# Text lookup beside the MLPs, centered patch weights, and a time mix that adds on TensorE

### What does this kernel compute?

```python
# image tokens: 4x4 patches @ pe_w.T + pe_b, then a layer norm over 64 channels
# text tokens: sum of 18 table rows (one for each n-gram size), scaled by 1/19
# time mix, one step of the scan over T = 3136 + 77 tokens:
no = jnp.maximum(o, u + kt)
a = jnp.exp(o - no)
b = jnp.exp(u + kt - no)
y = (a * p + b * vt) / (a * q + b)
no2 = jnp.maximum(w + o, kt)
a2 = jnp.exp(w + o - no2)
b2 = jnp.exp(kt - no2)
return ((a2 * p + b2 * vt, a2 * q + b2, no2), y)
# then a layer norm of y, a gate by sigmoid(r), a projection, and the residual
```

### What does the change do?

The patch weights and bias are multiplied by the centering matrix once, so that the embedding's matmul yields centered values; the matmul that centered them and the copy between are gone, the gain and shift move from ScalarE to VectorE, and a loop body holds sixteen strips instead of eight. The text's table rows are gathered in the MLPs (six columns in the first, five in the second), and a stage of its own behind each MLP reduces, transposes and places them. In time mix the sums of the denominator and of the numerator are made by two accumulating matmuls with the identity each; ScalarE evacuates the values and applies the gain; the variances share one PSUM bank, and the gate's and the output's matmul another; the order of operations on TensorE, ScalarE and VectorE changes.

```diff
...
+        self.ids = sb("txt_ids", [TXT_P, TXT_COLS, SIZES], U32)
...
-        conv, sq, logv, rstd, normed = (sb("pe_" + n, [P, 2, N]) for n in "conv sq logv rstd normed".split())
...
-        pconv, pcen, pvar, pt = ps("pconv", 512), ps("pcen", 4, 512), ps("pvar", 2, 512), ps("txt_pt", 512)
...
+        pconv, pvar = ps("pconv", 4, 512), ps("pvar", 2, 512)
+        pw, pb = ps("pw", 512), ps("pb", 512)
...
-        @block.gpsimd
-        def _(gp):
-            for n in range(NC):
-                for s in range(SIZES):
-                    gp.indirect_dma_start(out=rows[:, n, s, :], out_offset=None, in_=kit.d["tables"],
-                                          in_offset=bass.IndirectOffsetOnAxis(ap=ids[:, n, s:s + 1], axis=0),
-                                          ).then_inc(gathered[n], 16)
...
+            nc.tensor.matmul(pw[0:32, 0:P], wt[:, :], kit.center[:, :], start=True, stop=True).then_inc(fold_mm, 1)
+            nc.tensor.matmul(pb[:, 0:1], kit.center[:, :], kit.col("pe_b"), start=True, stop=True).then_inc(fold_mm, 1)
+            pe.wait_ge(fold_out, 2)
+            with pe.Fori(0, PAIRS // 2) as t:
...
+                        pe.wait_ge(normed_out, at(t, S, s - 3))
+                        nc.tensor.matmul(pconv[:, s % 4, 0:N], w[:, :],
+                                         patches[:, s // HALF % 2, (s % HALF) * N:(s % HALF + 1) * N],
...
-                        nc.tensor.matmul(pcen[:, c % 4, 0:N], kit.center[:, :], conv[:, c % 2, :],
-                                         start=True, stop=True).then_inc(cen_mm, 1)
...
+                        nc.scalar.activation(sq[:, s % 2, :], pconv[:, s % 4, 0:N], ACT.Square,
+                                             bias=bias[:, :]).then_inc(sq_out, 1)
...
+                        nc.vector.scalar_tensor_tensor(out=normed[:, c % 2, :], in0=pconv[:, c % 4, 0:N], scalar=bias[:, :],
+                                                       in1=rstd[:, c % 2, :], op0=ALU.add, op1=ALU.mult).then_inc(normed_out, 1)
...
+                        nc.vector.tensor_scalar(kit.stream[:, bass.ds(2 * t + s // K, 1), s % K * N:(s % K + 1) * N],
+                                                normed[:, s % 2, :].unsqueeze(1), kit.col("pe_ng"), kit.col("pe_nb"),
+                                                ALU.mult, ALU.add).then_inc(stream_out, 1)
...
+def mlp_and_text(kit, layer):
+
+
+
+    columns = (range(0, 6), range(6, TXT_COLS))[layer]
+    with kit.nc.sbuf_tensor(f"txt_rows{layer}", [TXT_P, len(columns), SIZES, C], F32) as rows:
+        mlp(kit, layer, rows, columns)
+        kit.clear()
+        place_text(kit, layer, rows, columns)
...
+def place_text(kit, layer, rows, columns):
+    nc = kit.nc
...
+            for g, group in enumerate(groups):
...
+            for batch in range(B):
+                a, z = max(batch * NTXT, low), min(batch * NTXT + NTXT, high)
+                if a < z:
+                    half = slice(C * (batch % 2), C * (batch % 2) + C)
+                    t = NIMG + a - batch * NTXT
+                    nc.scalar.activation(kit.stream[half, batch // 2, t:t + z - a], turned[half, a - low:z - low],
+                                         ACT.Copy).then_inc(text_out, 1)
...
+            for n in range(many):
+                dve.wait_ge(kit.gathered[first + n], 16 * SIZES)
...
+        @block.gpsimd
+        def _(gp):
+            for k, n in enumerate(columns):
+                for i in range(SIZES):
+                    gp.indirect_dma_start(out=rows[:, k, i, :], out_offset=None, in_=kit.d["tables"],
+                                          in_offset=bass.IndirectOffsetOnAxis(ap=kit.ids[:, n, i:i + 1], axis=0),
+                                          ).then_inc(kit.gathered[n], 16)
...
-        pcen, pvar, pk, pv, pr, pcen2, pvar2, pout = (
+        pcen, pvar, pk, pv, pcen2, pden, pnum, prout = (
...
-                for i, (bank, used, done) in enumerate(((pk, key_out, k_mm), (pv, val_out, v_mm), (pr, er_out, r_mm))):
-                    free(used, c, 1)
-                    nc.tensor.matmul(bank[:, 0:N], weights[:, i, :], h[:, :], start=True, stop=True).then_inc(done, 1)
+                free(key_out, c, 1)
+                nc.tensor.matmul(pk[:, 0:N], weights[:, 0, :], h[:, :], start=True, stop=True).then_inc(k_mm, 1)
+                free(val_out, c, 1)
+                nc.tensor.matmul(pv[:, 0:N], weights[:, 1, :], h[:, :], start=True, stop=True).then_inc(v_mm, 1)
+                free(er_out, c, 1)
+                pe.wait_ge(stream_out, at(p, K, c - 3))
+                nc.tensor.matmul(prout[:, 0:N], weights[:, 2, :], h[:, :], start=True, stop=True).then_inc(r_mm, 1)
+
+            def sum_denom(p, c, ready, free):
+
+                ready(b1_out, c)
+                ready(da_out, c)
+                free(logden_out, c, 1)
+                nc.tensor.matmul(pden[:, 0:N], kit.ident[:, :], ex[:, c % 2, 3, :], start=True, stop=False)
+                nc.tensor.matmul(pden[:, 0:N], kit.ident[:, :], da[:, :], start=False, stop=True).then_inc(denom_mm, 1)
+
+            def sum_numer(p, c, ready, free):
+
+                ready(nb_out, c)
+                free(y_out, c, 1)
+                nc.tensor.matmul(pnum[:, 0:N], kit.ident[:, :], nb[:, :], start=True, stop=False)
+                ready(na_out, c)
+                nc.tensor.matmul(pnum[:, 0:N], kit.ident[:, :], na[:, :], start=False, stop=True).then_inc(numer_mm, 1)
 
...
+                pe.wait_ge(logv_out, at(p, K, within(p, c + 4)))
+                nc.tensor.matmul(pvar[:, 0:N], kit.average[:, :], sq2[:, :], start=True, stop=True).then_inc(var2_mm, 1)
...
-            steps(pe, (0, center), (3, center_y), (0, variance), (3, variance_y), (0, project), (4, output))
+                pe.wait_ge(er_out, at(p, K, within(p, c + 4)))
+                nc.tensor.matmul(prout[:, 0:N], weights[:, 3, :], gated[:, :], start=True, stop=True).then_inc(out_mm, 1)
...
+            steps(pe, (0, center), (3, center_y), (0, variance), (2, sum_denom), (3, variance_y), (2, sum_numer), (4, output),
+                  (0, project))
...
+                ready(v_mm, c)
+                free(nb_out, c, 3)
+                nc.scalar.activation(val[:, lane3[c], :], pv[:, 0:N], ACT.Copy).then_inc(val_out, 1)
...
-                ready(denom_out, c)
-                nc.scalar.activation(denom[:, :], denom[:, :], ACT.Ln).then_inc(logden_out, 1)
+                ready(denom_mm, c)
+                free(recip_out, c, 1)
+                nc.scalar.activation(logden[:, :], pden[:, 0:N], ACT.Ln).then_inc(logden_out, 1)
...
+            def gain(p, c, ready, free):
+                ready(yn_out, c)
+                free(gated_out, c, 1)
+                nc.scalar.activation(ya[:, :], yn[:, :], ACT.Identity, bias=kit.col("ln_b"),
+                                     scale=kit.col("ln_w")).then_inc(ya_out, 1)
...
             steps(act, (0, square), (2, output_exponentials), (3, square_y), (0, deviation), (1, state_exponentials),
-                  (3, deviation_y), (2, reciprocal), (0, projected))
+                  (2, reciprocal), (3, deviation_y), (3, gain), (0, projected))
...
-            def denominator(p, c, ready, free):
-                ready(da_out, c)
-                ready(b1_out, c)
-                free(recip_out, c, 1)
-                nc.vector.tensor_tensor(denom[:, :], da[:, :], ex[:, c % 2, 3, :], ALU.add).then_inc(denom_out, 1)
...
-                nc.vector.tensor_tensor(numer[:, :], na[:, :], nb[:, :], ALU.add).then_inc(numer_out, 1)
...
+                nc.vector.tensor_tensor(y[:, c % 2, :], pnum[:, 0:N], recip[:, :], ALU.mult).then_inc(y_out, 1)
...
-            def gain(p, c, ready, free):
-                ready(yn_out, c)
-                free(gated_out, c, 1)
-                nc.vector.tensor_scalar(ya[:, :], yn[:, :], kit.col("ln_w"), kit.col("ln_b"),
-                                        ALU.mult, ALU.add).then_inc(ya_out, 1)
...
-            def value(p, c, ready, free):
-                ready(v_mm, c)
-                free(nb_out, c, 3)
-                nc.vector.tensor_copy(val[:, lane3[c], :], pv[:, 0:N]).then_inc(val_out, 1)
...
-            steps(dve, (1, maxima), (2, states), (0, project), (2, denominator), (3, norm_y), (3, gain), (0, value), (2, quotient),
-                  (4, output))
...
+            steps(dve, (1, maxima), (2, states), (0, project), (3, norm_y), (4, output), (2, quotient))
...
```

More of the change, by code:

```diff
@@ L184, in embed, with embed_images @@
 def embed(kit):
+    hash_text(kit, kit.ids)
+    embed_images(kit)
+def embed_images(kit):
     nc = kit.nc
[L192 to L200, removed]
+    N, K = STRIP, STRIPS
+    HALF, S = K // 2, 2 * K
     with ExitStack() as ctx:
@@ L205, in embed_all @@
         sems = lambda names: [sem(n) for n in names.split()]
-        w = sb("pe_w", [32, P])
+        wt, w, bias = sb("pe_wt", [P, 32]), sb("pe_w", [32, P]), sb("pe_bias", [P, 1])
         patches = sb("patches", [32, 2, HALF * N])
```

(172 more changed lines are left out.)

10 lines of the change are left out of this document (3 added, 7 removed).

### Where does the old version spend its time?

The page is one execution under the profiler, slowest core; times in us unless marked ns, Lnnn a source line. Parts: engine busy times, 40 slices in busy tenths (PEclk is TensorE's granted clock), DMA queues, the critical chain, the costliest instruction groups (busy, mean ns, idle before and its releaser), DMA issues. The chain is left out here.

```text
span 6460.3 us, 177249 instructions
## 1 busy us (share of the span) xinstructions
PE 5833.1 (90%) x63915; PEld 3605.8 (56%) x63915; DVE 3739.4 (58%) x7638; ACT 3307.1 (51%) x6394; POOL 3046.9 (47%) x3240
## 2 busy tenths in 40 slices
PE   7699999999898999999989866665999999999999
PEld 2366666666335666666653322222666666666666
DVE  3477777777226777777752499995444444444443
ACT  5455545545674544444557666664444444444443
POOL 6533333333002333333320277775666666666666
PEclk8799999999999999999999888887999999999999
DMA  3200000000000000000000000002555555555554
GB/s 40 30 1 2 1 1 1 1 1 1 2 0 10 1 2 2 2 2 2 1 2 0 2 1 1 0 1 54 125 115 121 115 122 122 121 120 116 120 123 105
DMA packets 54932, 256.62 MB, mean 40 GB/s; under 512 B 13330, under 2 KB 18290, under 8 KB 27824
## 3 DMA queue, kind: packets, MB, share of 16 engines
q1 hardware_dynamic: 47856, 240.80, 16.3%
q0 software_dynamic: 6336, 5.69, 1.2%
HBM read 229.94 MB, written 16.50 MB: 38 GB/s over the span
## 5 line engine op out<-in xcount | busy, mean ns | idle before, releaser
L504 POOL TENSOR_TENSOR scores<-scores,rmax 128x392 f32<-128x392 f32 x768 | 648.8, 845 | 1708.9 <-DVE rmax L777 1708.9
L1747 POOL TENSOR_TENSOR moe_hs<-moe_h,moe_spread 128x512 f32<-128x512 f32 x816 | 1021.1, 1274 | 517.1 <-PE moe_phid L1460 348.9
L669 ACT ACTIVATE pt<-pt_ps 98x512 f32<-98x512 f32 x1024 | 610.4, 596 | 1084.7 <-PE pt_ps L583 1081.8
L1558 ACT ACTIVATE moe_hidden<-moe_phid 128x512 f32<-128x512 f32 x1020 | 580.6, 597 | 973.5 <-PE moe_phid L1460 973.5
L1663 DVE TENSOR_SCALAR moe_hidden<-moe_phid 128x512 f32<-128x512 f32 x612 | 422.8, 691 | 1049.9 <-PE moe_phid L1460 1035.3
L1472 PEld LDWEIGHTS moe_pout<-moe_w,moe_hidden 128*64 128x64 f32 x26112 | 799.0, 138 | 248.8 <-ACT moe_hidden L1558 203.3
L1460 PE MATMUL moe_phid<-moe_hs,moe_w 64*128 64x512 f32 x3264 | 828.9, 627 | 42.4 <-issue 38.8
L772 DVE TENSOR_TENSOR scores<-pscore,score_bias 128x392 f32<-128x392 f32 x1024 | 577.0, 564 | 481.5 <-PE pscore L568 473.3
L1472 PE MATMUL moe_pout<-moe_w,moe_hidden 128*64 128x64 f32 x26112 | 853.9, 224 | 0.0
L596 PEld LDWEIGHTS po<-va,pt 98*64 98x64 f32 x16384 | 567.1, 139 | 189.3 <-issue 188.9
L596 PE MATMUL po<-va,pt 98*64 98x18 f32 x16384 | 669.3, 215 | 0.2
(11 more groups left out here) (218 smaller groups left out, 9294.4 us busy)
## 6 DMA issues: line engine op xcount, KB each, us to landing
moe_spread<-moe_rows SPq DMA_DIRECT2D x408, 512.0 KB, 6.6
fused_out<-moe_dev SPq DMA_DIRECT2D x102, 126.0 KB
moe_rows<-moe_wtt SPq DMA_DIRECT2D x51, 64.0 KB, 3.1
txt_rows<-in_tables,txt_ids POOLq DMA_INDIRECT x198, 3.3
patches<-in_patches SPq DMA_DIRECT2D x16, 196.0 KB, 3.3
score_bias<-in_amask SPq DMA_DIRECT2D x2, 784.0 KB
moe_hidden<-in_w SPq DMA_DIRECT2D x1, 1024.0 KB, 4.8
moe_hidden<-in_b SPq DMA_DIRECT2D x1, 1024.0 KB, 6.9
```

The lines of the kernel that those rows point to most:

```text
L504: nc.gpsimd.tensor_tensor(scores[:, w % 4, :, :], scores[:, w % 4, :, :], rmax[:, w % 4, :].unsqueeze(2).broadcast_to([P, NH, WIN]), ALU.s ...
L669: nc.scalar.activation(pt[:, v % 2, :, :].rearrange("p g q -> p (g q)"), pt_ps[0:2 * WIN, :], ACT.Exp).then_inc(pt_out, 1)
L1558: nc.scalar.activation(hidden[:, e % 4, b, :], phid[:, e % 2, b, 0:N], ACT.Relu).then_inc(hidden_act, 1)
L1747: nc.gpsimd.tensor_tensor(hs[:, e % 4, :], h1[:, q4 % 2, :], spread[:, e // SET % 2, e % SET, :], ALU.mult).then_inc(hs_out, 1)
```

### How fast was the old version?

| What | Value |
|---|---|
| median of 3 runs | 6470.04 us (6467.92 to 6478.76) |
| profiled execution, and its span | 6462.14 us, 6460.3 us |
| busy over the span: TensorE, VectorE, ScalarE, GpSimd | 90%, 58%, 51%, 47% |
| time mix, 4000 to 4200 us: TensorE, VectorE, ScalarE, GpSimd busy | 125.8, 182.8, 126.3, 157.0 us |
| embedding, 120 to 160 us: TensorE, VectorE, ScalarE, GpSimd busy | 31.3, 13.9, 27.2, 29.9 us |
| text at the end of the embedding, 240 to 280 us: TensorE, VectorE, ScalarE busy | 5.3, 24.0, 4.6 us |
| MLP, 1700 to 1800 us: TensorE, VectorE, ScalarE, GpSimd busy | 95.2, 23.5, 72.6, 0.0 us |
| granted clock of TensorE: time mix 4000 to 4200 us, MLP 1700 to 1800 us | 0.81, 0.98 |

### What did the forecast say?

Time mix was taken as bound by the loop from key through da to the next key, with six more matmuls in it. 6470 + 95 (time mix) - 50 (embedding and text) = 6515 us, range 6415 to 6600.

### What happened to the run time?

The edit cost 2.8% of the run time.

The kernel takes 6657.31 us (median of 3 runs, 6642.01 to 6661.07) where it took 6470.04: a ratio of 1.028, 95% interval 1.0251 to 1.0309. The profiled execution took 6642.01 us, its span is 6639.8 us.

The account below looks back on a forecast made before the run.

Parts of the forecast that it names:

- the ring from key over maxima, scan and da to the next key: Time mix: loop of 7.96 us to da's end, plus seven matmuls 5.55 and hand-overs 0.8, makes a 14.3 us step.
- the middle: Time mix: 95 us more taken, from a span of 35 to 140 us over 56 steps.
- the term that failed: Time mix: steps lengthened by the matmuls between da and the next key, counted as 95 us more.
- The sum for the low rate: Time mix: first three matmuls after da at 1.72 us each, giving a 16.2 us step, 140 us more.
- the price at full rate: Time mix: all seven matmuls behind da at full rate, 5.55 us, giving a 14.3 us step, 35 us more.
- The second miss: Embedding: a matmul and an evacuation go, bodies drain less often; 75 us back of about 215 for 64 strips.
- The text's terms: Text: a tail of some 35 us leaves the embedding; two serial stages behind the MLPs cost some 60 us.
- the 50 that were counted on: Embedding and text stages together: net 50 us less.
- The way to the other side: Time mix: TensorE at full rate, VectorE's loop operations shortened to about 13 us; near 6380 us; faster by over 0.2%: chance 0.26.

### Why was the prediction right in direction and too small?

The main cause of the outcome (6657 us where the kernel before takes 6470) is the place and the rate of the sums that time mix now makes on TensorE. They stand in TensorE's order between the product da and the matmul of the next key, so each step's ring (key, running maximum, scan, da, then the next key) goes through six more matmuls, and these run mostly at TensorE's low clock, since TensorE has waited for da. Time mix grew by 176 us, 16.88 us a step instead of 13.69. With the sums alone put back on VectorE a step took 14.59 us and the kernel 6527 us; with the old time mix and the new embedding and text stages the kernel took 6470 us, level with before (ratio 0.9986). With only the copy of the values and the gain put back on VectorE a step stayed at 16.89 us.

The prediction said that VectorE's relief would buy nothing, as the ring from key over maxima, scan and da to the next key would set the step. That held: VectorE's busy time fell from 182.8 to 107.4 of 200 us, and the step grew. In the kernel before, VectorE's list had closed the step, and the key was ready 2.6 us before the maximum started; the six matmuls used up that slack and made the step 3.2 us longer.

It put the step between 14.3 us (all seven matmuls at full rate, 5.55 us) and 16.2 us (three of them at the low rate), and took 95 us more for the stage, near the middle. This is the term that failed: the stage took 176 us more. The sum for the low rate was also too small as it stood: three matmuls at the 1.72 us that it named, in place of 0.93, add 2.4 us and make a step of 16.7 us, or 168 us over 56 steps, where it said 16.2 and 140. The seven took 8.41 us: behind an idle time of 3.7 us, the first starts were 1.66, 1.53, 1.53 and 1.22 us apart, so three were slow and a fourth in part, where the rest went at 0.77. The middle was no likely case: the kernel before had shown, behind its 4.5 us wait in each step, the low rate. With four matmuls of no use put in the wait the seven took 5.63 us and the step 14.59 us. So the price at full rate was about right (14.3 us predicted), and the 2.3 us a step that the low rate adds (126 us over 55 steps) were counted at less than half. The Trainium skill, "TensorE: Matmul & The Clock Gate", section "HAM oscillation — how this bites in real kernels", describes a kernel in which a wait between bursts of matmuls throttles TensorE again each turn, there for a DMA; the rows here agree, with da as what is waited for (granted clock 0.80 with the wait, 0.99 with it filled).

The second miss: the prediction expected 75 us from the embedding's 64 strips, for the matmul and the evacuation that went. They got 14.6 us shorter (from 205.9 to 191.3). It counted the operations that went and not the rate of those that stayed. Before, the matmuls had run partly at either rate (granted clock about 0.8); after the change nearly all of them ran at the low one: 1.60 us from start to start, 3.2 us a strip, and TensorE without a gap. With the patch matmul's contraction padded by zero rows from 32 to 128 the matmuls began 0.66 us apart, a strip took 1.69 us, and the whole kernel 6572 us.

The text's terms were right in kind: the tail in the embedding went (from the last strip's normed values to the first attention 3.0 us where it had been 34.6), and two serial stages cost 34 us behind the MLPs (60 predicted), whose stretches grew by 40 in all. The embedding, with 53 us less, and these stretches left 12 us of the 50 that were counted on.

The way to the other side that the prediction named, TensorE at full rate and VectorE's operations freed from GpSimd's competition, didn't come: the clock was 0.80, and from the maximum's start to the end of da it took nearly what it had (median over the steps from 3720 to 4400 us 7.85 us, before 7.93). Even with the wait filled the kernel stayed 0.4% slower than before (6504 us): 14.59 us a step.

### What carries over to other kernels?

Moving work off the busiest engine pays only as far as the next path round the step allows: here VectorE closed the step before, the path over the key had 2.6 us to spare, and the moved work was put on that path. Follow one value round a whole step, and add what each engine's order puts ahead of the operation that passes it on. Matmuls placed right behind a wait are priced at the rate that the rows show behind such a wait; where TensorE has to wait in each step, harmless matmuls in that wait gave back 2.3 us of 16.9 here. Before cutting matmuls from a stage, see from their durations at which of its two clocks it runs: here fewer matmuls at the low clock took nearly as long as more of them at a mix of both.

### What did the runs show of the hardware that was not expected?

More work made TensorE's step shorter: four added matmuls of 0.77 us each in a 3.7 us wait cut the step from 16.88 to 14.59 us, with the granted clock at 0.99 instead of 0.80.

TensorE stayed at the low rate through nearly the whole embedding, some 190 us, though its matmuls followed one another without a gap; only a few, around 122 and 170 us and behind a wait of 0.3 us, started 0.85 us apart. With the same number of matmuls and columns, and 96 rows of zeros added to the contraction of every second one, they ran at full rate, 0.66 instead of 1.60 us apart. By what means the padding does this isn't shown; that it decides it here is. The Trainium skill, "TensorE: Matmul & The Clock Gate", section "What's actually happening", says that the throttled state is the default and that activity releases it; the rows of this embedding differ, in that matmuls without a gap did not release it.

The granted clock that the trace prints did not always match the matmuls: it read 1.00 from 40 to 120 us of the embedding and 0.54 from 120 to 200 us, with matmuls 1.60 us apart in both.
